# Bias products grouped behind the transposes, weight loads reported five behind, and rows loaded and stored from GpSimd's queue

### What is the reference?

```python
def reference(x, itok_B_0_63, L0_cond_W, L0_cond_b):      # x (128, 64, 256), ids (128,)
    selected_W = L0_cond_W[itok_B_0_63]                    # W (64, 256, 256)
    selected_b = L0_cond_b[itok_B_0_63]                    # b (64, 256)
    out = jnp.einsum('bsd,bdh->bsh', x, selected_W) + selected_b[:, None, :]
    return x + out
```

### Which lines change?

Six things change. (1) For each group the four bias products are issued together, after the transposes of the next group and ahead of all of the group's products; group 0 thus waits for all of `bias_copied` before its first pair. (2) SyncE reports load n-5 ahead of issuing load n, rather than n-8. (3) ScalarE issues weight loads 2, 4 and 6. (4) Rows of groups 3 to 15 are loaded by GpSimd, group g+2 once group g is transposed; rows of groups 1 and 2 are issued by SyncE after the category ids have landed. (5) GpSimd stores groups 0 to 13, each two groups behind; SyncE keeps group 14 and its part of group 15. (6) The identity and `is_sample` are made first, so GpSimd spreads the mask earlier.

```diff
-X_AFTER_LOAD = {3: 4, 4: 9, 5: 14, 6: 19, 7: 24, 8: 29, 9: 33, 10: 37, 11: 41, 12: 45, 13: 50, 14: 58}
-POOL_QUADS = 24
-PLAN_STEPS = {"first": 8, "bias": 12, "list": 13, "slots": 15}
+X_AHEAD = 2
+REPORT_BEHIND = 5
+SHARED_LOADS = 8
+POOL_GROUPS = 14
+PLAN_STEPS = {"samples": 6, "first": 9, "bias": 12, "list": 13, "slots": 15}
+STORES_AT = {g + 2: (g,) for g in range(POOL_GROUPS)}
...
+        def stores_until(g):
+            return 16 * QUADS_IN_GROUP * (g // X_SLOTS + 1)
+
+        def load_rows(engine, g):
+            engine.dma_start(rows[:, g % X_SLOTS, :, :], x_groups[g]).then_inc(x_loaded[g], 16)
...
@@ sync
-            load_rows(0)
+            load_rows(sp, 0)
             sp.dma_start(bias_nat[:, :], bias).then_inc(bias_loaded, 16)
+            sp.wait_ge(cats_loaded, 32)
             for g in range(1, FIRST_X):
-                load_rows(g)
+                load_rows(sp, g)
...
-                if n >= LOADS_IN_FLIGHT:
-                    report(n - LOADS_IN_FLIGHT)
+                if n >= REPORT_BEHIND:
+                    report(n - REPORT_BEHIND)
                 if n >= CERTAIN_LOADS:
                     load_weights(sp, n, part(word, n % WORD), cond=loads > n)
-                elif n >= 1:
+                elif n >= SHARED_LOADS or n % PAIR == 1:
                     load_weights(sp, n, part(word, n % WORD))
-                for g, after in X_AFTER_LOAD.items():
-                    if after == n:
-                        load_rows(g)
-            for n in range(C - LOADS_IN_FLIGHT, C):
+            for n in range(C - REPORT_BEHIND, C):
                 report(n)
-            load_rows(GROUPS - 1)
-            for q in range(POOL_QUADS, last_group):
+            for q in range(QUADS_IN_GROUP * POOL_GROUPS, last_group):
...
@@ gpsimd
             pool.wait_ge(zeros_set, 1)
+            pool.affine_select(out=ident[:, :], in_=zeros[:, :], compare_op=ALU.not_equal, fill=1.0, base=0,
+                               pattern=[[-1, P]], channel_multiplier=1).then_inc(consts_ready, 1)
...
-            pool.affine_select(out=ident[:, :], in_=zeros[:, :], compare_op=ALU.not_equal, fill=1.0, base=0,
-                               pattern=[[-1, P]], channel_multiplier=1).then_inc(consts_ready, 1)
-            pool.wait_ge(plan_step, PLAN_STEPS["bias"])
+            pool.wait_ge(plan_step, PLAN_STEPS["samples"])
             pool.tensor_copy(rows_of_sample[:, :, :], is_sample[:, :].unsqueeze(2).broadcast_to([ROWS, TILE, HALF])
                              ).then_inc(rows_spread, 1)
...
-            for q in range(POOL_QUADS):
-                pool.wait_ge(sums_added, q + 1)
-                store_quad(pool, q, stored[q // QUADS_IN_GROUP % X_SLOTS])
+            for at in range(1, GROUPS):
+                pool.wait_ge(halves_transposed, K * (at + 1))
+                g = at + X_AHEAD
+                if g < GROUPS:
+                    if g >= X_SLOTS:
+                        pool.wait_ge(stored[g % X_SLOTS], stores_until(g - X_SLOTS))
+                    load_rows(pool, g)
+                for g in STORES_AT.get(at, ()):
+                    for q in range(QUADS_IN_GROUP * g, QUADS_IN_GROUP * (g + 1)):
+                        pool.wait_ge(sums_added, q + 1)
+                        store_quad(pool, q, stored[g % X_SLOTS])
@@ scalar
             load_weights(act, 0, words_read(mybir.EngineType.Activation, cat_row_i[0:1, 0:1], C - 1)[0])
+            act.wait_ge(plan_read, 1)
+            for n in range(PAIR, SHARED_LOADS, PAIR):
+                if n == PAIR or n % WORD == 0:
+                    word = words_read(mybir.EngineType.Activation, load_words[0:1, n // WORD:n // WORD + 1],
+                                      2 ** (WORD * BITS) - 1)[0]
+                load_weights(act, n, part(word, n % WORD))
@@ vector
+            dve.wait_ge(consts_ready, 1)
+            V.tensor_reduce(is_sample[:, :], ident[0:ROWS, 0:ROWS].rearrange("p (a c) -> p c a", c=TILE),
+                            AX_X, ALU.max).then_inc(plan_step, 1)
             dve.wait_ge(cats_loaded, 32)
...
-            V.tensor_reduce(is_sample[:, :], ident[0:ROWS, 0:ROWS].rearrange("p (a c) -> p c a", c=TILE),
-                            AX_X, ALU.max).then_inc(plan_step, 1)
...
@@ tensor, in group(g)
                 pe.wait_ge(xT_ready, K * (g + 1))
+                if g == 0:
+                    pe.wait_ge(first_bias_ready, 2)
+                    pe.wait_ge(rows_spread, 1)
+                    pe.wait_ge(bias_copied, 2)
+                if PAIRS_IN_GROUP * g == PAIRS_IN_TILE:
+                    pe.wait_ge(bias_ready, 2)
                 for pair in range(PAIRS_IN_GROUP):
                     t = PAIRS_IN_GROUP * g + pair
                     q = t // PAIR
-                    if pair % PAIR == 0:
-                        if q == 0:
-                            pe.wait_ge(first_bias_ready, 2)
-                            pe.wait_ge(rows_spread, 1)
-                        if q == 1:
-                            pe.wait_ge(bias_copied, 2)
-                        if t == PAIRS_IN_TILE:
-                            pe.wait_ge(bias_ready, 2)
-                        if q >= BANKS:
-                            pe.wait_ge(sums_added, q - BANKS + 1)
-                    to = sums(pair)
+                    if pair % PAIR == 0 and q >= BANKS:
+                        pe.wait_ge(sums_added, q - BANKS + 1)
                     sample = PAIR * (t % PAIRS_IN_TILE)
-                    T.matmul(to, rows_of_sample[:, sample:sample + PAIR, :].rearrange("r h s -> r (h s)"),
+                    T.matmul(sums(pair), rows_of_sample[:, sample:sample + PAIR, :].rearrange("r h s -> r (h s)"),
                              bias_parts[:, t // PAIRS_IN_TILE, :],
                              start=(pair % PAIR == 0 or g == GROUPS - 1), stop=False, skip_group_check=True)
+
+                for pair in range(PAIRS_IN_GROUP):
+                    t = PAIRS_IN_GROUP * g + pair
+                    to = sums(pair)
                     pe.wait_ge(even_weights_ready, t + 1)
```

More of the change, by code:

```diff
@@ L54, in build_cond_residual @@
     assert WEIGHT_SLOTS == GROUP and PAIRS_IN_GROUP == WORD and C % LOADS_IN_FLIGHT == 0
-    assert all(X_AFTER_LOAD[g] - LOADS_IN_FLIGHT + 1 >= min(C, GROUP * (g - X_SLOTS + 1) + QUAD - 1)
-               for g in range(X_SLOTS, GROUPS - 1))
+    assert REPORT_BEHIND <= LOADS_IN_FLIGHT
+    assert all(at >= g + 2 and at + X_AHEAD < g + X_SLOTS + 1 for at in STORES_AT for g in STORES_AT[at])
     x_groups = x.rearrange("(g p h) s d -> g (h s) p d", p=PAIRS_IN_GROUP, h=PAIR)
@@ L135, in build_cond_residual @@
         w_loads_done = sem("w_loads_done")
-        x_loaded = [sem(f"x_loaded{n}") for n in range(X_SLOTS)]
+        x_loaded = [sem(f"x_loaded{n}") for n in range(GROUPS)]
         stored = [sem(f"stored{n}") for n in range(X_SLOTS)]
@@ L175, in _ @@
             sp.dma_start(cat_col_i[:, :], cat.rearrange("(b a) -> b a", a=1)).then_inc(cats_loaded, 16)
[L177 to L181, removed]
             def report(n):
@@ L220, in _ @@
                 store_pair(sp, p, last_stored)
-            for s in range(X_SLOTS):
-                sp.wait_ge(stored[s], 16 * sum(q // QUADS_IN_GROUP % X_SLOTS == s for q in range(POOL_QUADS)))
-            sp.wait_ge(last_stored, 16 * (last_group - POOL_QUADS + PAIRS_IN_GROUP))
+            for g in range(POOL_GROUPS - X_SLOTS, POOL_GROUPS):
+                sp.wait_ge(stored[g % X_SLOTS], stores_until(g))
+            sp.wait_ge(last_stored, 16 * (last_group - QUADS_IN_GROUP * POOL_GROUPS + PAIRS_IN_GROUP))
         @block.gpsimd
@@ L336, in _ @@
                 V.memset(powers[:, n:n + 1], float(2 ** (BITS * n))).then_inc(plan_step, 1)
-            steps[0] += 1 + WORD
+            dve.wait_ge(consts_ready, 1)
+            V.tensor_reduce(is_sample[:, :], ident[0:ROWS, 0:ROWS].rearrange("p (a c) -> p c a", c=TILE),
+                            AX_X, ALU.max).then_inc(plan_step, 1)
+            steps[0] += 2 + WORD
+            assert steps[0] == PLAN_STEPS["samples"]
             dve.wait_ge(cats_loaded, 32)
             step(V.tensor_copy(cat_col[:, :], cat_col_i[:, :]))
-            dve.wait_ge(consts_ready, 1)
+            dve.wait_ge(consts_ready, 2)
             step(V.scalar_tensor_tensor(out=same_ahead[:, :], in0=cat_row_i[:, :], scalar=cat_col[:, 0:1],
@@ L353, in _ @@
                             iota_part[0:C, 0:1], None, ALU.is_equal).then_inc(plan_step, 1)
-            V.tensor_reduce(is_sample[:, :], ident[0:ROWS, 0:ROWS].rearrange("p (a c) -> p c a", c=TILE),
-                            AX_X, ALU.max).then_inc(plan_step, 1)
-            steps[0] += 4
+            steps[0] += 3
             assert steps[0] == PLAN_STEPS["bias"]
@@ L419, in _ @@
             pe.wait_ge(plan_step, PLAN_STEPS["first"])
-            pe.wait_ge(consts_ready, 2)
+            pe.wait_ge(consts_ready, 3)
             T.matmul(place_ps, ahead_or_self[:, :], is_first[:, :], start=True, stop=True).then_inc(plan_products, 1)
```

(2 more changed lines are left out.)

### What does the profiler show before the change?

One profiled execution on the slowest core, in us unless ns is written; L12 is line 12 of the kernel. 1 busy time (PEld: TensorE's weight loads), 2 busy tenths in 40 slices (PEclk: granted clock), 3 DMA queues, 4 the chain that ended last, 5 costly groups with the idle time before them and its releaser, 6 DMA issues.

```text
span 122.2 us, 2914 instructions
## 1 busy us (share of the span) xinstructions
PE 104.9 (86%) x732; PEld 57.2 (47%) x732; DVE 52.4 (43%) x121; ACT 56.8 (46%) x99; POOL 27.2 (22%) x41
## 2 busy tenths in 40 slices
PE   0038997979799969859999999999999999999991
PEld 0025653344364535327455545464555645454440
DVE  0095321653536342344444444444453636363631
ACT  0040333262926435278475656564746566666400
POOL 5041039522222201222132222222222220000000
PEclk9999999999999999986999999999999999999999
DMA  0494999999999999999999999974613222222252
GB/s 17 144 340 148 261 312 359 347 347 367 370 373 390 361 383 360 369 370 370 363 360 378 378 383 370 340 265 136 223 68 106 93 87 86 86 86 86 91 172 86
DMA packets 27647, 31.24 MB, mean 256 GB/s; under 512 B 1840, under 2 KB 26096, under 8 KB 27632
## 3 DMA queue, kind: packets, MB, share of 16 engines
q1 hardware_dynamic: 25152, 24.25, 60.7%
q0 software_dynamic: 1920, 6.29, 13.7%
q10 hardware_dynamic: 560, 0.52, 1.3%
HBM read 25.30 MB, written 8.39 MB: 276 GB/s over the span
## 4 chain that ended last, share of the span: by engine, by line
PE 54%; SPq 26%; issue 9%; DVE 4%; DMA 4%; DVEq 0%
PE mm_ps L495 36%; SPq L156 17%; PE xt_ps L410 9%; PE mm_ps L486 7%; SPq L150 4%; DMA cat_col_i<-in_itok_B 4%; SPq L181 4%; PE xt_ps L495 2%; DVE place_powers L364 1%; DVE w_slot L282 1%; SPq L186 0%; DVE rows L384 0%; PE xt_ps L486 0%; SPq L174 0%; DVE same_ahead L342 0%
## 5 line engine op out<-in xcount | busy, mean ns | idle before, releaser
L495 PE MATMUL mm_ps<-w_slot,xT 128*64 128x256 f32 x496 | 69.6, 402 | 5.9 <-ACT w_slot L282 4.3
L282 ACT COPY w_slot<-w_all 128x512 f32 x64 | 39.1, 620 | 44.8 <-SPq L186 25.0
L495 PEld LDWEIGHTS mm_ps<-w_slot,xT 128*64 128x64 f32 x496 | 31.4, 139 | 24.7 <-DVE w_slot L282 6.2
L384 DVE TENSOR_TENSOR rows<-mm_ps,rows 128x512 f32<-128x512 f32 (+1 forms) x32 | 21.6, 674 | 36.9 <-PE mm_ps L495 36.5
L282 DVE COPY w_slot<-w_all 128x512 f32 x64 | 26.5, 443 | 21.4 <-SPq L186 21.1
L162 POOL DMA_DIRECT2D out<-rows x24 | 17.7, 737 | 57.9 <-DVE rows L384 57.9
L410 PE MATMUL xt_ps<-ident,rows 128*128 128x128 f32 x128 | 20.1, 307 | 0.0
L294 ACT COPY xT<-xt_ps 128x512 f32<-128x512 f32 x32 | 17.3, 585 | 4.3 <-PE xt_ps L410 4.3
L410 PEld LDWEIGHTS xt_ps<-ident,rows 128*128 128x128 f32 x128 | 15.9, 156 | 7.2 <-issue 7.2
L486 PE MATMUL mm_ps<-bias_parts,rows_of_sample 96*128 96x256 bf16 x62 | 17.8, 287 | 0.0
L486 PEld LDWEIGHTS mm_ps<-bias_parts,rows_of_sample 96*128 96x128 bf16 x62 | 6.1, 98 | 18.8 <-issue 18.8
(11 more groups left out here) (44 smaller groups left out, 16.5 us busy)
## 6 DMA issues: line engine op xcount, KB each, us to landing
w_all<-in_L_cond_W SPq DMA_DIRECT2D x63, 256.0 KB
rows<-in_x SPq DMA_DIRECT2D x16, 512.0 KB, 7.3
out<-rows POOLq DMA_DIRECT2D x24, 256.0 KB, 5.8
out<-rows SPq DMA_DIRECT2D x6, 256.0 KB, 2.1
w_all<-in_L_cond_W ACTq DMA_DIRECT2D x1, 256.0 KB
out<-rows SPq DMA_DIRECT2D x2, 128.0 KB, 1.7
out<-rows ACTq DMA_DIRECT2D x2, 128.0 KB, 1.7
cat_row_i<-in_itok_B SPq DMA_DIRECT2D x1, 64.0 KB, 3.7
```

The lines of the kernel that those rows point to most:

```text
L282: copy(w_slot[:, PAIR * p + half, :, :].rearrange("p k h -> p (k h)"), w_all[:, bass.ds(c, 1), :, :].rearrange("p c k h -> p (c k h)")).th ...
L384: V.tensor_tensor(to, sums, to, ALU.add).then_inc(sums_added, 1)
L495: last = T.matmul(to[HALF * half:HALF * (half + 1), :], xT[:, slot, k, j, :], w_slot[:, j, k, :], start=False, stop=(k == K - 1), skip_gro ...
```

### How fast was the old version?

| | before |
|---|---|
| median of 3 runs (lowest to highest) | 123.1 us (123.02 to 125.05) |
| the profiled execution: its own time / its span | 123.96 us / 122.2 us |
| mean granted TensorE clock in it | 0.986 |
| TensorE busy (matmul) | 104.9 us (86%) |
| ScalarE / VectorE / GpSimd busy | 56.8 / 52.4 / 27.2 us |
| moved by DMA | 31.24 MB, mean 256 GB/s |
| row loads (512 KB): issue to landing, median | 7.3 us |
| GpSimd stores (256 KB): issue to landing, median | 5.8 us |

### Faster or slower?

Run time went down by 8.5%.

| | before | after |
|---|---|---|
| median | 124.07 us (4 runs, 123.02 to 125.43) | 113.64 us (4 runs, 111.92 to 114.42) |
| ratio to before | | 0.9146, 95% interval 0.8924 to 0.9369 |
| profiled execution: its time / span | 123.96 / 122.2 us | 114.42 / 112.6 us |
| mean granted TensorE clock in it | 0.986 | 0.955 |

The change makes the kernel faster by 8.5%. Its clock fell twice behind waits for weights.

The account below looks back on a forecast made before the run. The prediction took weights as the bound up to about 55 us and TensorE from there. Its sum was 123.1 - 6 (weights and start) - 1 (clock) - 3.5 (bias products) + 1 (row wait) = 113.6 us, between 109.5 and 118.5.

Parts of the forecast that it names:

- Who bounds the kernel, and where: Whole kernel: it waits for weights up to about 55 us and is bound by TensorE from there on.
- The start: Before the first products at 18.94 us: an earlier mask copy gives back about 1.3 us; ScalarE's three loads get eight out sooner.
- The weights: Up to 55 us: rows move behind weights (8 us of traffic), reports come three loads sooner; 6 us gained with the start.
- The clock's microsecond: Between 52 and 62 us: TensorE's clock had fallen to 0.83 behind waits; some 1 us gained.
- the sooner report: Weight loads up to 55 us: a report comes three loads of 0.78 us sooner, counted within the 6 us gained.
- The bias products: TensorE-bound part: three of four bias products save 0.1 us each, 0.3 us for a group, 3.5 us over the part.
- Waiting for the rows of group 3: GpSimd loads them only after the bias split, about 22 us; landing takes 7.3 us, so TensorE may wait 1 to 2 us.

### Why was the prediction right in its total and wrong in two terms?

The main cause of the measured gain is the order of the bias products: issued four in a row, they interrupt the narrower float32 products once a group and not four times. With that alone, all loads, reports and stores left as they were, the kernel took 115.6 us, 6.6% less than before (ratio 0.9338, 0.9258 to 0.9417). With everything but that it took 121.96 us, 1.5% less (ratio 0.9854, 0.9809 to 0.9898). The whole change gave 113.64 us, 8.5% less.

- **Who bounds the kernel, and where: right.** The prediction had weights as the bound up to about 55 us and TensorE from there. After the change TensorE still waits for the copies of weights up to 52.4 us (8.2 us for ScalarE's alone) and never after 60 us.
- **The start: right, but for a part that it didn't name.** It expected 1.3 us back from `place_powers`, which ran while GpSimd was making its mask copy, and something from sharing the first loads. `place_powers` took 0.23 us in place of 1.52 us and the first products began at 16.34 us in place of 18.94 us. The Trainium skill, page "SBUF — State Buffer", section "Who interferes with whom", has a cause: VectorE and GpSimd share one pair of ports, locked for a whole instruction by whichever starts first, and a VectorE `tensor_scalar` can be one that needs it. The traces agree: before, GpSimd's copy ran from 7.72 to 9.61 us and the VectorE instruction, issued at 8.11 us, ended at 9.63 us. Another 0.95 us came from the category ids, in use at 5.03 us in place of 5.98 us: the rows of groups 1 and 2 (1 MB) are no longer issued ahead of their landing. In all three traced kernels that issue these rows at 2.75 us the ids are in use at 5.98 to 6.21 us, in all five that hold them back at 4.98 to 5.30 us; no run changed this alone.
- **The weights: wrong, this is a term that was mis-sized.** The prediction counted 6 us gained by 55 us, the start included, because rows no longer run ahead of the weights and reports come three loads sooner, and 1 us more from the clock. In the profiled execution the gain by then was 55.10 - 54.04 = 1.06 us, less than the start alone had given. The other three executions were 0.7 to 2.5 us shorter in span, so by an estimate the gain in them was up to 3.6 us, if the part behind took as long. The clock's microsecond isn't shown: its mean was 0.955 here, against 0.986 before, and 0.985, 0.954 and 1.000 in the other three. The step that failed is the sooner report, counted as a gain. SyncE waits for load n-5, no longer n-8, before it issues load n; so the news comes sooner, but SyncE can have just five loads out. A load took about 7.5 us to land where the chain of waits ran through it, SyncE waited 13.7 us for landings, and the engines moved 311 GB/s between 12 and 54 us, where the prediction had taken 370 as given and the kernel before moved 353. Reported eight behind with all else as in the kernel after, the same point came at 48.75 us, 5.3 us sooner, at 350 GB/s and a clock of 1.0, and the kernel took 108.67 us. The second cause is the queue of the rows: loaded from ScalarE's queue instead of GpSimd's, reports still five behind, the point came at 50.25 us and the kernel took 110.83 us. So the 6 us were there to be had (55.10 - 48.75 = 6.35 us), and the depth of five and the queue of the rows gave most of them back.
- **The bias products: right mechanism, less than half the size.** The prediction had 0.3 us for a group, from the step of a bias product alone (0.21 to 0.11 us), so 3.5 us. That part measured 0.31 us. It left out what the bias product did to the float32 products beside it: eight of them took 1.01 us between bias products and take about 0.90 us in an unbroken row of 32, 0.44 us more for a group. In all a group fell by 5.84 - 5.07 = 0.77 us, times 11 groups 8.5 us, the whole of what was gained after 55 us.
- **Why the float32 products get shorter: width.** They use weights 64 wide, two at once for the lower and upper half of the output; the bias product used 128. (That two run at once shows in the bias products: two halves together took 0.11 us, as one of full width does behind another.) Split into two bias products of 64, in the old order, the kernel before took 114.51 us against 123.8 us (one run each): 5.05 us a group, bias products at 0.11 us and eight float32 products at 0.86 us. The Trainium skill, page "TensorEngine Tiling (Array Packing)", section "Key Properties", says that changing the tiling mode drains TensorE. The runs agree and give it a price here: 0.26 us for each turn there and back, since a group took 5.07 us with one turn, 5.33 us with two and 5.84 us with four. The traces show what goes with a turn: the full-width weights take 0.10 us to load, no longer than two of half width (0.11 us), but their load starts only with their own product, while the half-width loads start 0.21 us ahead of theirs.
- **Waiting for the rows of group 3: smaller than the 1 to 2 us predicted.** TensorE waited 0.4 us for those rows, at 27 us.

That the total agreed, 113.6 us forecast and 113.64 us measured, is luck. For everything up to 55 us the forecast had 6 + 1 - 1 = 6 us and the trace has 1.06 us, 4.9 us less; for the bias products it had 3.5 us and the trace has 8.5 us, 5.0 us more. An agreement of the sum didn't show that its terms were right; the split at the point where the bound changes showed that they were not.

### What carries over to other kernels?

Where TensorE is the bound, price a small product by what it does to its neighbours, not by its own step alone: here a full-width product among half-width ones cost 0.26 us on top of its own 0.11 us, more than half of it in the products beside it. Group such products, or give them the width of their neighbours, which needed no new order at all. And when a wait for a transfer is moved closer to its issue, look at both effects: the news comes sooner, but fewer transfers are out at once, and the landing time (over 7 us here) against the number in flight bounds the rate.

### What did the runs show of the hardware that was not expected?

- Going from full-width products to half-width ones and back cost 0.26 us beyond the products' own time, with the same types; with equal widths, bfloat16 and float32 products alternated at no measurable cost (0.11 + 0.86 us for a pair).
- Full-width weights of the bias product were loaded in 0.10 us, but only once the half-width products before them were through; half-width weights were loaded 0.21 us ahead, under the products before.
- With two queues busy, GpSimd's took 48.3% of the DMA engines' time with 449 packets and 1.58 MB, and SyncE's 45.8% with 1,576 packets and 1.52 MB. Packets of 3.5 KB against 1 KB gave the first queue as many bytes for far fewer packets.
- A VectorE instruction on 128x4 elements, 0.23 us by itself, took 1.52 us while a GpSimd copy was on.
- With five 256 KB loads out, each landing in about 7.5 us, the engines moved 311 GB/s between 12 and 54 us; with eight out, the loads seen took about 9 us each and the engines moved 350 GB/s.
